# First attention of a two-layer model on 8 cores: ten transposes a step, issued singly between the passes of the output products

### What does this kernel compute?

```python
q = (x @ w_q)...; k = (x @ w_k)...; v = (x @ w_v)...        # 32 query heads, 8 key/value heads
lq = x @ w_lq
lk = (lq @ w_lk)...; lv = (x @ w_lv)...                     # 32 latent heads
q, k, lk = (_apply_rope(t, cos, sin) for t in (q, k, lk))
attn = _causal_attn(q, k, v, SCALE)                         # softmax(mask(q k^T * scale)) v
lat = _causal_attn(q, lk, lv, SCALE)
return attn @ w_o + lat @ w_lo
```

### Which lines change?

In steps where both an output product and transposes exist (s from 3 to 63), the transposes are issued one at a time. Piece 0 (four transposes) goes one after the first and one after the second pass of output products 0 and 1. The six of pieces 1 and 2 are placed so: one ahead of output product 2, two between its passes, one ahead of output product 3, two between its passes. The first transpose of each piece carries that piece's waits. Steps outside that range keep their order. The other engines' programs are unchanged.

```diff
+def mm3_between(pe, out, a, b, start, stop, between):
+
+    (ah, al), (bh, bl) = a, b
+    pe.matmul(out, ah, bl, start=start, stop=False, skip_group_check=True)
+    between()
+    pe.matmul(out, al, bh, start=False, stop=False, skip_group_check=True)
+    between()
+    return pe.matmul(out, ah, bh, start=False, stop=stop, skip_group_check=True)
...
-            def transposes(u, pc):
-                if not exists(u):
+            def transpose(u, pc, place):
+
+                places = [(j, i) for j in PT_PIECES[pc] for i in range(j, TB)]
+                if not exists(u) or place >= len(places):
                     return
                 n = 3 * u + pc
-                pe.wait_ge(exp_done, TB * (u + 1))
-                wait(pe, pT_lo, n - 1)
...
+                if place == 0:
+                    pe.wait_ge(exp_done, TB * (u + 1))
+                    wait(pe, pT_lo, n - 1)
+                j, i = places[place]
...
+                if place == len(places) - 1:
+                    last.then_inc(pT_done, 1)
...
-                mm3(pe, bank_of(item), oT[:, u % 2, t * P:(t + 1) * P], wo[:, u % WS, :], True, True).then_inc(proj_done, 1)
+                mm3_between(pe, bank_of(item), oT[:, u % 2, t * P:(t + 1) * P], wo[:, u % WS, :], True, True,
+                            between).then_inc(proj_done, 1)
+
+            def turning_between(u, pcs):
+                ahead = iter([(pc, place) for pc in pcs for place in range(sum(TB - j for j in PT_PIECES[pc]))])
+
+                def between():
+                    for pc, place in itertools.islice(ahead, 1):
+                        transpose(u, pc, place)
+                return between
...
+                mixed = s < U and exists(s - LAG)
+                if mixed:
+                    between = turning_between(s - 1, (0,))
+                    out_product(s - LAG, 0, between)
+                    out_product(s - LAG, 1, between)
+                    output(s - 2)
+                    between = turning_between(s - 1, (1, 2))
+                    between()
+                    out_product(s - LAG, 2, between)
+                    between()
+                    out_product(s - LAG, 3, between)
+                else:
...
```

More of the change, by code:

```diff
@@ L11 @@
+import itertools
 from contextlib import ExitStack
@@ L832, in scores, with transposes @@
                         (kh[:, 0:(i + 1) * P], kl[:, 0:(i + 1) * P]), True, True).then_inc(scored, 1)
-            def transposes(u, pc):
-                if not exists(u):
+            def transpose(u, pc, place):
+                places = [(j, i) for j in PT_PIECES[pc] for i in range(j, TB)]
+                if not exists(u) or place >= len(places):
                     return
                 n = 3 * u + pc
-                pe.wait_ge(exp_done, TB * (u + 1))
-                wait(pe, pT_lo, n - 1)
[L840 to L845, removed]
+                if place == 0:
+                    pe.wait_ge(exp_done, TB * (u + 1))
+                    wait(pe, pT_lo, n - 1)
+                j, i = places[place]
+                at = PT_AT[j] - PT_AT[PT_PIECES[pc][0]] + (i - j) * P
+                last = pe.transpose(ps_t[:, n % 2, at:at + P],
+                                    prob[:, u % 2, SCORE_AT[i] + j * P:SCORE_AT[i] + (j + 1) * P], ident[:])
+                if place == len(places) - 1:
+                    last.then_inc(pT_done, 1)
+            def transposes(u, pc):
+                for place in range(TB):
+                    transpose(u, pc, place)
             def output(u):
@@ L857, in output, with out_product @@
                 last.then_inc(o_done, 1)
-            def out_product(u, t):
+            def out_product(u, t, between=lambda: None):
                 if not exists(u):
@@ L873, in _ @@
                 scores(s)
[L874 to L886, removed]
+                mixed = s < U and exists(s - LAG)
[10 more added lines that the diff above has]
+                else:
+                    if s < U:
+                        transposes(s - 1, 0)
+                    out_product(s - LAG, 0)
+                    out_product(s - LAG, 1)
+                    output(s - 2)
+                    if s >= U:
+                        transposes(s - 1, 0)
+                    out_product(s - LAG, 2)
+                    out_product(s - LAG, 3)
+                    transposes(s - 1, 1)
+                    if s == 1:
+                        keep_busy(pe, ps_o, ident, 24)
+                    transposes(s - 1, 2)
                 for item in items(s):
```

### Where does the old version spend its time?

How to read it: one execution, slowest core, us unless ns; L and a number is a source line. 1 busy time by engine, 2 the same in 40 slices (tenths; PEclk the granted TensorE clock), 3 DMA queues, 4 the chain that set the end, 5 groups by cost and what they waited for, 6 DMA issues and landing times. The chain is left out here.

```text
span 1173.1 us, 17733 instructions; the slowest of 8 cores (1167.2 to 1173.1 us)
## 1 busy us (share of the span) xinstructions
PE 1062.9 (91%) x5483; PEld 889.5 (76%) x5483; DVE 859.7 (73%) x1836; ACT 676.8 (58%) x1558; POOL 659.6 (56%) x511
## 2 busy tenths in 40 slices
PE   3989999999899999999989999998797788788877
PEld 2778888888788888888878888886475667567655
DVE  5358868878877887886886787787587566665657
ACT  5467657756655765665755676563661455444455
POOL 3566736845755773673675476562763365644343
PEclk9999999999999999999999999999988998989989
DMA  8111421312131132142212113201421243432631
GB/s 248 50 36 47 117 73 55 106 48 73 55 107 63 61 102 73 46 117 64 63 54 55 41 50 82 55 1 44 146 63 54 89 118 99 122 111 90 197 110 46
DMA packets 76811, 94.87 MB, mean 81 GB/s; under 512 B 5712, under 2 KB 40528, under 8 KB 76720
## 3 DMA queue, kind: packets, MB, share of 16 engines
q1 hardware_dynamic: 76720, 93.75, 26.8%
HBM read 93.21 MB, written 0.26 MB: 80 GB/s over the span
## 5 line engine op out<-in xcount | busy, mean ns | idle before, releaser
L551 ACT ACTIVATE a_prob<-a_prob,a_neg 128x384 f32<-128x384 f32 (+3 forms) x256 | 141.3, 555 | 173.4 <-DVE a_neg L680 173.4
L481 POOL TENSOR_TENSOR a_rope<-a_rope,a_sin 128x512 f32<-128x512 f32 x72 | 93.0, 1291 | 212.5 <-ACT a_rope L532 212.5
L715 DVE SCALAR_TENSOR_TENSOR all_acc<-a_ps_x,a_inv,all_acc 128x512 f32<-128x512 f32 x236 | 176.4, 747 | 21.6 <-PE a_ps_x L64 3.6
L673 DVE CUSTOM_DVE_ANT_0 a_prob<-wide_ps_wide,a_mask 128x384 f32<-128x384 f32 (+3 forms) x256 | 112.6, 485 | 46.0 <-PE wide_ps_wide L64 46.0
L62 PE MATMUL a_ps_x<-a_wo_lo,a_oT_hi 128*128 128x512 f32 x256 | 112.1, 438 | 13.1 <-DVE a_rope L623 8.9
L697 DVE TENSOR_TENSOR a_pT_lo<-a_ps_t,a_pT_hi 128x384 fp32r<-128x384 f32 (+1 forms) x192 | 109.1, 596 | 11.3 <-ACT a_pT_hi L560 5.6
L484 POOL TENSOR_TENSOR a_rope<-a_rope 128x512 f32<-128x512 f32 x72 | 94.4, 1311 | 13.6 <-DVE a_rope L623 2.9
L64 PE MATMUL a_ps_x<-a_wo_hi,a_oT_hi 128*128 128x512 f32 x256 | 100.6, 393 | 0.0
L63 PE MATMUL a_ps_x<-a_wo_hi,a_oT_lo 128*128 128x512 f32 x256 | 100.4, 392 | 0.0
L469 POOL TENSOR_TENSOR a_wo_lo<-wide_ring,a_wo_hi 128x512 fp32r<-128x512 f32 x65 | 84.6, 1302 | 23.8 <-ACT a_wo_hi L524 23.8
L843 PE MATMUL a_ps_t<-all_ident,a_prob 128*128 128x128 f32 x640 | 91.1, 273 | 3.4 <-DVE a_pT_lo L697 3.4
(11 more groups left out here) (361 smaller groups left out, 3368.1 us busy)
## 6 DMA issues: line engine op xcount, KB each, us to landing
wide_ring<-in_L_attn_w_q SPq DMA_DIRECT2D x64, 256.0 KB, 3.1
wide_ring<-in_L_attn_w_o SPq DMA_DIRECT2D x64, 256.0 KB, 2.8
all_x<-in_L_wmod SPq DMA_DIRECT2D x11, 1024.0 KB, 7.2
wide_ring<-in_L_attn_w_lv SPq DMA_DIRECT2D x32, 256.0 KB, 3.0
wide_ring<-in_L_attn_w_lo SPq DMA_DIRECT2D x32, 256.0 KB, 2.6
wide_ring<-in_L_ffn_w SPq DMA_DIRECT2D x24, 256.0 KB, 2.9
wide_ring<-in_L_attn_w_k SPq DMA_DIRECT2D x16, 256.0 KB, 3.0
wide_ring<-in_L_attn_w_v SPq DMA_DIRECT2D x16, 256.0 KB, 3.1
```

The lines of the kernel that those rows point to most:

```text
L481: pool.tensor_tensor(swapped[:, n % 2], swapped[:, n % 2], k["sin"][:], ALU.mult).then_inc(sin_done, 1)
L551: act.activation(row, row, ACT.Exp, bias=neg[:, u % 2, i:i + 1], scale=SCALE, accum_out=total[:, u % 4, i:i + 1]).then_inc(exp_done, 1)
L673: dve.tensor_tensor_reduce(prob[:, u % 2, SCORE_AT[i]:SCORE_AT[i] + (i + 1) * P], ps_s[:, bank, at:at + (i + 1) * P], k["mask"][:, S - (i ...
L715: dve.scalar_tensor_tensor(total_to[:, t, :], bank_of(item), inv[:, u % 4, t:t + 1], total_to[:, t, :], ALU.mult, ALU.add).then_inc(bank_f ...
```

### What were the times without the change?

| | |
|---|---|
| time, median of 3 runs | 1175.61 us (1173.4 to 1175.71) |
| profiled execution, slowest core | 1173.1 us (cores 1167.2 to 1173.1) |
| TensorE busy | 1062.9 us, 91% |
| TensorE weight loads | 889.5 us, 76% |
| VectorE busy | 859.7 us, 73% |
| ScalarE busy | 676.8 us, 58% |
| GpSimd busy | 659.6 us, 56% |
| 350 to 500 us: TensorE, VectorE busy of 150 us | 148.78, 121.35 |
| granted clock, 200 to 750 us | 0.99 to 1.00 |

### What did the forecast say?

TensorE was taken to bound the first attention, VectorE second. Half of 61 steps losing 0.25 us gives 8 us, less 2 us from shorter transpose runs: about +6 us, 1181 us, range 1170 to 1192.

### Faster or slower?

The kernel now needs 1.4% more time.

The changed kernel took 1193.29 us (median of 4 runs, 1192.29 to 1195.23) against 1175.66 us for the kernel before in the same runs: 1.0145 of its time, 95% interval 1.013 to 1.0161, or 17 us slower. Its profiled execution spans 1193.5 us.

The account below looks back on a forecast made before the run.

Parts of the forecast that it names:

- The transposes cost the same: Ten moved transposes in each of 61 steps: 0.12 us each in a run, term between 0 and -0.06 us a step.
- The bank of piece 0: Piece 2's first transpose, ahead of the fourth output product, waits for VectorE's subtraction of piece 0; half of steps lose 0.25 us.
- the kind that the prediction had read: Two steps, fourth products near 510 and 519 us: ends move 510.61 to 510.85 and 519.75 to about 520.0.
- in other steps VectorE is ahead and nothing is lost: Steps outside the half that loses 0.25 us: piece 0's subtraction is done in time, loss 0.
- The strongest way to the other side: Transposes fill third and fourth products' waits (0.1 to 0.3 us a step), subtraction ready: 1168 us; faster given 0.22.
- the kind of step whose next scores wait for GpSimd: First step read: next scores wait for GpSimd until 511.42 anyway, which hides its loss of 0.2 us.

### Why was the prediction right in direction and too small?

The kernel became slower by 17 us where the prediction's sum gave 6. **The main cause is where the ten transposes stand against VectorE's work, not that they stand between passes.** Moving pieces 1 and 2 (three transposes each) as unbroken runs to about the changed kernel's places, piece 1 ahead of output product 2 and piece 2 between products 2 and 3, with nothing between any two passes, cost 12.1 of the 17 us.

**The transposes cost the same: nearly right.** The prediction set 0.12 us for each in a run and between 0 and 0.06 us a step to be gained by single ones. In a run they follow each other every 0.109 us. (The prediction's 0.71 us for a run of six held about 0.05 us in which the next load already waited for VectorE.) Between passes a transpose and a pass take 0.345 us together (for example loads at 519.32 and 519.66), against 0.109 + 0.232 = 0.341 apart. So there was no gain, and a small cost: mixing piece 0 (four transposes) alone cost 1.5 us, and mixing pieces 1 and 2 alone cost 1.37% where moving them as runs cost 1.03%, about 4 us more, though the intervals of the two overlap. The Trainium skill, page "TensorE: Matmul & The Clock Gate", section "LDWEIGHTS (loading the stationary operand)", puts a load at its columns over 1.2 in ns, 107 ns for 128 columns; the trace agrees with 0.109 us. The granted clock stayed between 0.98 and 1.00 from 200 to 750 us (slowest core), against 0.99 to 1.00 before, so the clock explains none of it.

**The bank of piece 0: right where it was read, wrong elsewhere.** The prediction said that the first transpose of piece 2, now ahead of output product 3, would wait for VectorE's subtraction of piece 0 out of the same bank, and that half of the steps would lose 0.25 us by it. That wait occurred: in the step around 520 us the subtraction starts at 519.70, the transpose can load only at 520.50, and product 3, whose own bank was free, waits behind it. In the 11 steps of the kind that the prediction had read, where the wait is longest, the size was right too: 0.19 us lost in each, where 0.2 to 0.25 were forecast. But there are 11 of them and not 30, and they lost 2.1 us in all. **The step that failed is "in other steps VectorE is ahead and nothing is lost":** the other 48 lost 0.2 to 0.3 us each, 13.6 of the 15.7 us lost in the steps followed (59 of the 61 changed), and in 37 of them piece 2 came late as well, mostly by 0.1 to 0.2 us. The trace of the kernel before could have shown it. In one of these other steps it reads:

```profile
561.61 0.69 DVE L697 TENSOR_TENSOR a_pT_lo<-a_ps_t,a_pT_hi 128x512 fp32r<-128x512 f32 x1
...
562.54 0.81 PEld L843 LDWEIGHTS a_ps_t<-all_ident,a_prob 128*128 128x128 f32 x6
562.77 0.82 PE L843 MATMUL a_ps_t<-all_ident,a_prob 128*128 128x128 f32 x6
```

The subtraction ends at 562.30, and the load of the fourth transpose, the first of piece 2, starts near 562.99: a lead of 0.69 us. That is just what the three passes of product 3 take, and the change put this transpose ahead of them. A transpose that waits loads 0.12 us after the subtraction's end, so it had to come late. The lead was 0.33 to 0.72 us in 52 of the 59 steps (core 2). Against the kernel with piece 1 alone moved, which lost 6.1 us, moving piece 2 as well took the loss to 12.1 us.

**The first projection: missing from the sum.** The prediction let the projections start as soon as product 3 and the last transposes were done, and put no price on the banks of products 2 and 3. A projection needs the bank of product 2, which VectorE frees. From the end of the product's last pass to the projection's first matmul it takes about 1.15 us: 0.25 until VectorE begins, 0.75 for its addition, 0.05 until the weight load starts, 0.11 for the load (in the run with piece 1 moved alone the pass ends at 567.28 and the load starts at 568.33). Before, the three passes of product 3 and six transposes, 0.69 + 0.65 = 1.34 us, stood in between and hid it in 46 of the 59 steps; in the other 13, where VectorE came late, about 0.04 us was lost already. With three transposes moved ahead of product 2's end, 1.02 us remain, and 0.14 us is lost in the steps where piece 2 does not wait; where it does, its wait takes the place of this one. Moving only piece 1 ahead of product 2, unmixed, cost 6.1 us. With pieces 0 and 1 mixed and piece 2 behind product 3, moving piece 1's three mixed transposes from product 2 into product 3, so that six stand behind product 2 again, took the loss from 9.9 to 3.6 us. Second projections waited as well, 0.50 us at 595.90: in 14 steps they lost about 0.4 us each, 5.8 us in sum; by this the projections grew 5.0 us, as other steps gave some back.

**What came back.** The strongest way to the other side, that transposes fill the waits of output products 2 and 3, did occur: 4.1 us went away ahead of product 2, and the idle time ahead of all products' first loads fell from 28.8 to 18.5 us. It was outweighed. In the kind of step whose next scores wait for GpSimd the loss was partly hidden, as forecast: its projection stretch shrank from 0.92 to 0.70 us.

What stays open is the small part of mixing: 4.9 us by the times (17 us less the 12.1 of the runs moved unmixed), 3.6 us by the weight loads of the steps followed. Of the latter, 2.7 stand around products 2 and 3, 1.3 around products 0 and 1 and 0.9 in the scores, and 1.4 came back around the values. No run took these apart.

### What carries over to other kernels?

In a software pipeline on alternating banks, work that stands late in a step is often the cover for another engine's release. Before moving it, list for each bank when its last reader ends and when its next writer starts, in every kind of step, and not only in the step where the wait shows. Here three 0.11 us transposes moved ahead used up a margin of 0.19 us (1.34 - 1.15), and a lead of 0.69 us was spent on a move of 0.69 us; both cost more than the waits that were filled. The Trainium skill, page "Perfetto Trace Analysis", section "Matmuls", advises to rotate independent groups through different banks so that the evacuation of one overlaps the next group's matmuls; this trace agrees, and adds that with two banks the overlap held only while the work between was longer than the evacuation and its signals, 1.15 us here.

### What did the runs show that was not expected?

A wait of TensorE may show no idle time in the page, because modelled ends of matmuls run over it. Where piece 1 alone was moved ahead of product 2, the step lost 0.15 us without a mark on its row at 568.33; only the starts of the weight loads, 0.60 us from the first of three transposes to the next load, tell it. PE's busy time rose by 14 us in the changed kernel while it did the same work.

Two waits in one step need not add up. The transpose that waited for VectorE pushed the first projection back, and so took the place of the projection's own wait for VectorE. It came late by 13 us in sum; yet with it back behind product 3, late by no more than 0.02 us in any step, and piece 1 still mixed into product 2, the kernel lost 9.9 us, 7 us less than the 17.
